# Routed feed-forward: rows gathered in the expert loop through a slot table, and gated answers added onto rows in DRAM

## The chip, the cores and the metric

The kernel runs on one core of one Trainium2 chip. The metric is the device time of one execution in microseconds (us), the median of several. A core has TensorE (PE; PEld is its loading of weights), VectorE (DVE), ScalarE (ACT), GpSimd (POOL), SyncE (SP), which only issues transfers, and 16 DMA engines that all queues share.

## The reference

A decoder of two layers on x [1, 2048, 256] in float32. Layer 0 is a state space block, attention to a context of 1601 rows and a routed feed-forward; layer 1 is self-attention over one batch row, causal attention to the same context and an expert-choice feed-forward. A layer norm follows each. The change is in layer 0's routed feed-forward:

```python
logits = x @ router_W + router_b                  # 8 experts
w, idx = jax.lax.top_k(logits, 2)
gates = one_hot(idx) * softmax(w)                 # [.., 8], two of them not zero
xhat = (x - mean) * rsqrt(var + EPS)
h = xhat[:, :, None, :] * ln_g + ln_b             # per expert
a = gelu(h @ W1 + b1)                             # 256 -> 1024
y = a @ W2 + b2 + x[:, :, None, :]                # 1024 -> 256
out = sum over experts of y * gates
x = layernorm(x + out)
```

So a row becomes x * (1 + g1 + g2) + g1 * answer1 + g2 * answer2.

## The kernel before

`X` holds the 2048 rows in SBUF as 16 tiles of 128 rows by 256; `xT` holds them turned, and after the router has read it the routed stage stores the normed rows in it as `hat`. The stages run one after the other, each in blocks; at the end of a block all engines meet, so a block starts when the slowest of them has ended.

`route_ahead` (L852) has its own block, in which GpSimd zeroes a tile. It hands a list of three transfers to the context stage, which SyncE issues there (L693): the router's weights and bias, and zeroes for `route_slots`, a DRAM buffer of 39 tiles of 128 rows.

`route_to_two` (L903) then has three blocks.

*Routing.* PE makes the logits and turns them (L980, L985). DVE picks the first and second expert of each row, and PE counts with products over 0/1 tiles how many earlier rows chose the same expert (L990 to L996). From this DVE works out for each of the 4096 (row, choice) pairs its slot in a list ordered by expert, in which each expert begins on a tile of 128 slots (L1081 to L1093, `position`), and for each of the 39 slot tiles its expert (L1095 to L1098, `expert`). Meanwhile ACT makes `hat` (L1024) and SyncE loads all of W2, 8 MB (L972).

*Expert loop.* GpSimd scatters the 16 tiles of `hat`, twice each, into `route_slots` with 32 indirect DMAs (L1145). SyncE waits for all of them and then reads slot tiles back one by one into two buffers `rows` (L1151). A step k of the 39 on PE is the first product of tile k+1 (32 products, L1202), the turn of tile k+2 (L1194) and the second product of tile k (16 products, L1213). ACT scales the turned rows (L1236) and applies the GELU (L1244), DVE adds `b2` to the answer (L1264), and SyncE stores it to `route_answers` (L1169) and loads W1 of step k+3 (L1155), the rows of step k+4 and `b2` of step k+2 (L1159). These loops run over pairs of steps with a hardware loop. PE begins the second product of k only when `answer_kept` says that answer k-1 has been kept.

*Combine.* GpSimd gathers the two answers of each row from `route_answers`, 32 indirect DMAs into `combine_got` (L1319). DVE scales `X` by `own`, 1 + g1 + g2 (L1383), adds the two gated answers of each row (L1389, L1393) and takes the statistics for the next norm, four quarters of four tiles each. In the same block the keys and values of layer 1's context attention are made: SyncE loads the context, wk and wv (L1302), PE makes eight units of keys and thirteen of values (L1331, L1338), ACT and DVE cut each key unit into three bfloat16 parts in a ring of four buffers, and SyncE stores them (L1306, four transfers a unit) and the values at the end (L1309). DVE's list puts its cuts between the quarters of the rows:

```python
for q in range(Q):
    for t in tiles: scale X by own
    for n in range(q * (N + 1) // Q, (q + 1) * (N + 1) // Q):
        cut(n)
    dve.wait_ge(fetched[q], 2 * GT * 16)
    for t in tiles: X += gate * got   (twice), then bn_stats
```

The last stage of the kernel, `experts_choose` (L1986), works in another way: it stores the rows to DRAM twice (`choice_rows_in`, `choice_rows_out`), gathers from the first in its loop (L2255), adds weighted answers to the second with an indirect DMA that accumulates (L2268), and reads the sum back into `X` (L2249). Its SyncE loads three weight tiles of 512 KB per expert (L2240).

## Time and profile before

| | |
|---|---|
| median of 3 runs | 2105.62 us (2103.61 to 2112.08) |
| the profiled execution | 2108.11 us |
| its span, first to last instruction | 2106.4 us |
| granted TensorE clock over the span | 0.901 |
| busy: PE, PEld, DVE, ACT, POOL | 83%, 57%, 55%, 42%, 23% |
| routed stage: routing, expert loop block, combine | 820 to 846, 846 to 1186, 1186 to 1243 us |

Times within the profile count from the first instruction. The granted clock is a share of the full 2.4 GHz; 0.5 is the lower level, 1.2 GHz. A shape such as 128x256 f32 is partitions by elements. "x32" is a count. In a timeline each line is the start, the busy time, the engine ("SPq" is SyncE's queue), the line of the kernel, the operation with what it writes and reads, and in brackets how long the engine had been idle and what ended that. The time to landing of a DMA counts from the end of its issue to the arrival of its last part.

### The profile page before, as it was taken

The numbers are of one execution on the slowest core, as the hardware profiler recorded it, in microseconds if no ns is written. First come the engines' busy times: TensorE is split into PE (matmuls) and PEld (weight loads), VectorE is DVE, ScalarE is ACT, GpSimd is POOL, SyncE is SP. The second block draws the span as 40 slices with busy tenths as digits, with TensorE's granted clock in tenths as the row PEclk, the third lists the DMA queues.
The fourth block names the chain that finished last, engine by engine and source line by source line (L and its number), as shares of the span: only waits on it lengthen the run. The fifth ranks groups of instructions, "written<-read, shape, count | busy, mean of one in ns | idle before, by whom it ended". The sixth has DMA issues, their size and how long they took to land. (4 is left out here: it accounts for less than half of the span.)

```text
span 2106.4 us, 31802 instructions
## 1 busy us (share of the span) xinstructions
PE 1741.0 (83%) x10347; PEld 1196.1 (57%) x10348; DVE 1162.5 (55%) x2139; ACT 893.4 (42%) x1640; POOL 492.7 (23%) x351
## 2 busy tenths in 40 slices
PE   5989999999869996099999747699997999932794
PEld 3357777777658994099999534133332333421573
DVE  5457787877644445000000255788886888768413
ACT  2376777776123334043443222056564656420011
POOL 0018888888301110500000323000000000000141
PEclk9789999999989998599999878699998999965697
DMA  2004343333130003355566462500202020020354
GB/s 74 3 16 91 81 94 82 85 81 85 31 134 1 0 0 161 133 177 199 194 197 207 143 155 76 169 26 2 55 3 56 2 56 2 1 80 0 108 167 125
DMA packets 88095, 176.47 MB, mean 84 GB/s; under 512 B 12978, under 2 KB 54412, under 8 KB 82332
## 3 DMA queue, kind: packets, MB, share of 16 engines
q1 hardware_dynamic: 73132, 145.61, 21.7%
q0 software_dynamic: 14848, 29.37, 6.9%
q8 instruction: 67, 1.10, 0.2%
q14 instruction: 48, 0.39, 0.1%
HBM read 122.16 MB, written 36.01 MB: 75 GB/s over the span
## 5 line engine op out<-in xcount | busy, mean ns | idle before, releaser
L1890 DVE TENSOR_REDUCE heads_partial<-heads_round 128x1 f32<-128x401 f32 (+11 forms) x715 | 369.9, 575 | 89.3 <-PE heads_round L1792 51.4
L587 POOL TENSOR_TENSOR mamba_read<-mamba_state,mamba_c_all 128x1024 f32<-128x1024 f32 x128 | 312.5, 2460 | 197.2 <-DVE mamba_state L567 153.6
L1874 ACT ACTIVATE heads_probs<-heads_scores 128x1024 f32<-128x1024 f32 (+4 forms) x296 | 260.3, 918 | 214.9 <-PE heads_scores L1824 107.5
L567 DVE TENSOR_TENSOR_SCAN mamba_state<-mamba_decay,mamba_a_log,mamba_ring 128x512 f32<-128x512 f32 x192 | 232.4, 1264 | 63.5 <-ACT mamba_decay L530 51.6
L1792 PE MATMUL heads_round<-heads_k,heads_q 96*128 96x401 bf16 (+11 forms) x715 | 227.2, 360 | 29.4 <-DVEq L1905 16.2
L530 ACT ACTIVATE mamba_decay<-mamba_dt,mamba_rate 128x512 f32<-128x512 f32 x256 | 184.5, 721 | 63.4 <-DVE mamba_state L567 58.9
L474 PEld LDWEIGHTS mamba_ring<-mamba_diag_b,mamba_x 128*128 128x128 f32 x1536 | 182.4, 192 | 33.9 <-issue 30.9
L1264 DVE TENSOR_TENSOR route_answer<-route_answer_ps,route_b 128x256 f32<-128x256 f32 x39 | 16.6, 424 | 322.0 <-PE route_answer_ps L1213 322.0
L474 PE MATMUL mamba_ring<-mamba_diag_b,mamba_x 128*128 128x128 f32 x1536 | 183.7, 275 | 2.2 <-DVE mamba_state L567 1.5
L1792 PEld LDWEIGHTS heads_round<-heads_k,heads_q 96*128 96x128 bf16 x715 | 63.5, 98 | 214.5 <-DVE heads_partial L1890 148.7
L486 PE MATMUL mamba_y_ps<-mamba_read,ident 128*128 128x512 f32 x384 | 180.5, 593 | 2.3 <-POOL mamba_read L587 2.3
L1821 PE MATMUL heads_scores<-heads_q,heads_k 99*128 99x512 bf16 (+4 forms) x592 | 170.7, 359 | 5.0 <-issue 5.0
L1202 PEld LDWEIGHTS route_hiddenT_ps<-route_rowsT,route_W 128*128 128x128 f32 x1248 | 149.6, 197 | 5.8 <-ACT route_rowsT L1236 2.1
L1202 PE MATMUL route_hiddenT_ps<-route_rowsT,route_W 128*128 128x128 f32 x1248 | 150.2, 280 | 3.2 <-ACT route_rowsT L1236 3.2
L1839 PE MATMUL heads_mixed_ps<-heads_probs,heads_quad_values 128*32 128x512 f32 (+4 forms) x1184 | 142.4, 553 | 0.0
L1213 PE MATMUL route_answer_ps<-route_W,route_hiddenT 128*128 x624 | 141.2, 379 | 0.7 <-DVE route_answer L1264 0.7
L1213 PEld LDWEIGHTS route_answer_ps<-route_W,route_hiddenT 128*128 128x128 f32 x624 | 115.5, 190 | 15.2 <-issue 1.1
L1236 ACT ACTIVATE route_rowsT<-route_turned_ps,route_ln_b,route_ln_g 128x128 f32<-128x128 f32 x78 | 31.4, 453 | 208.3 <-PE route_turned_ps L1194 208.3
L506 ACT ACTIVATE mamba_diag_b<-ident,mamba_b_col 128x128 f32<-128x128 f32 x256 | 99.0, 389 | 47.1 <-PE mamba_ring L474 46.1
L1319 POOL DMA_INDIRECT combine_got<-route_answers,route_position x32 | 31.8, 994 | 309.0 <-POOLq L41 299.5
L486 PEld LDWEIGHTS mamba_y_ps<-mamba_read,ident 128*128 128x128 f32 x384 | 65.8, 191 | 50.1 <-issue 46.4
L567 DVE TENSOR_TENSOR_SCAN mamba_state<-mamba_decay,mamba_ring 128x512 f32<-128x512 f32 x64 | 73.4, 1203 | 31.0 <-ACT mamba_decay L530 24.7
(416 smaller groups left out, 2691.3 us busy)
## 6 DMA issues: line engine op xcount, KB each, us to landing
route_W<-in_L_ffn_W_dram SPq DMA_DIRECT2D x39, 1024.0 KB, 4.9
mamba_c_all<-mamba_spread SPq DMA_DIRECT2D x64, 256.0 KB, 3.4
mamba_inner<-mamba_read POOLq DMA_DIRECT2D x32, 512.0 KB, 5.6
heads_q<-heads_q SPq DMA_DIRECT2D x20, 384.0 KB, 5.9
heads_k<-heads_k SPq DMA_DIRECT2D x20, 300.2 KB, 8.5
route_slots<-route_zero SPq DMA_DIRECT2D x1, 4992.0 KB, 16.5
route_b<-in_L_ffn_b_dram SPq DMA_DIRECT2D x39, 128.0 KB, 2.9
route_rows<-route_slots SPq DMA_DIRECT2D x39, 128.0 KB, 4.6
```

The lines of the kernel that those rows point to most:

```text
L474: last = nc.tensor.matmul(to[:, tb * P:(tb + 1) * P], dtxT(c, tb)[:, m * P:(m + 1) * P], diag_b[k % DIAGS][:, tb, :], start=True, stop=True)
L486: last = nc.tensor.matmul(y_ps[:, m0 + e, :], ident[:], read[p % READS][:, e, :], start=(n == 0), stop=(n == NS - 1), skip_group_check=True)
L530: nc.scalar.activation(decay[u % DECAYS][:], dt[:, m, c * C:(c + 1) * C], ACT.Exp, scale=rate[:, m, n:n + 1]).then_inc(decay_ready, 1)
L567: nc.vector.tensor_tensor_scan(state[p % STATES][:, u % PAIR, :], decay[u % DECAYS][:], ring[:, slot_of_unit[u] % RING, :], carry[:, n, m: ...
L587: nc.gpsimd.tensor_tensor(read[p % READS][:], state[p % STATES][:], c_all[k % 2][:].unsqueeze(1).broadcast_to([P, PAIR, C]), ALU.mult).the ...
L1202: last = nc.tensor.matmul(hiddenT_ps[h][:, f, :], W1[h][:, b, f * P:(f + 1) * P], rowsT[h][:, b, :], start=(b == 0), stop=(b == DB - 1))
L1213: last = nc.tensor.matmul(answer_ps[:, 0:D], hiddenT[h][:, f, :], W2[:, bass.ds(e * FB + f, 1), :].rearrange("p a b -> p (a b)"), start=(f ...
L1792: last = nc.tensor.matmul(to[:, 0:size], queries[h][j][0:ROWS, t * P:(t + 1) * P], keys[h][j][0:ROWS, c0:c0 + size], start=True, stop=not ...
L1821: last = nc.tensor.matmul(scores[p][0:m, e, c:512], keys[h][j][:, k * P:k * P + m], queries[h][j][:, g * GS + c:(g + 1) * GS], start=True, ...
L1839: last = nc.tensor.matmul(mixed_ps[j * VW:(j + 1) * VW, c:512], quad_values[h][0:m, k, j, :], probs[u % 2][0:m, j, c:512], start=(k == 0), ...
L1874: nc.scalar.activation(probs[u % 2][0:m, 2 * p:2 * p + 2, c:512], scores[p][0:m, :, c:512], ACT.Exp, scale=SCALE).then_inc(probs_ready, 1)
L1890: V.reduce_max(partial[:, j * GT + t, c:c + 1], source[:, 0:size], AX_X).then_inc(piece_done, 1)
```

## The change

The slots and the stored answers go. In the routing block SyncE stores `hat` to DRAM (`route_hat`), ACT scales `X` by `own` and SyncE stores that, too (`route_rows_out`, with 128 spare rows behind it). DVE and PE make a table from slot to row: for each pair, a 0/1 vector of its place within a tile (`hot_place`) and its row number and gate, the gate in three bfloat16 parts, at its tile (`info`); 32 bfloat16 products add them up to `found`, from which DVE makes `take` (row to gather), `give` (row to add to; a spare row for an empty slot) and `share` (gate). In the loop GpSimd gathers a tile of `hat` rows by `take`, DVE multiplies the answer by `share`, and GpSimd adds it onto `route_rows_out` by `give`, each such transfer only after the one before has landed. After the loop SyncE reads the rows back to `X` in four transfers. The combine block keeps only the key and value work and the statistics. W2's load moves ahead to the context stage, in place of the zeroing, and the first W1 and b2 loads move to the routing block. SyncE's, GpSimd's and DVE's loops are written out. The programs of PE and ACT in the loop stay. In the routing block DVE has seven small instructions more after the gates: `own`, and the gates' three parts. The diff, cut to its core (of the loop block's SyncE, the removed lines are not shown: its loads of rows and stores of answers):

```diff
 def route_ahead(nc, keep, w):
-    with nc.Block() as block:
-        @block.gpsimd
-        def _(pool):
-            nc.gpsimd.memset(zero[:], 0.0).then_inc(zero_ready, 1)
-            pool.wait_ge(zero_ready, 1)
     ahead = [(rw[:], w["router_W"], router_loaded), (rb[:], w["router_b"], router_loaded),
-             (slots.rearrange("(p j) d -> p j d", p=P), zero[:].unsqueeze(1).broadcast_to([P, NT, D]), slots_zeroed)]
+             (W2[:].rearrange("p (e b) f -> p e b f", e=E), w["W2"], W2_loaded)]
...
 # routing block, sync
-                    sp.dma_start(W2[:].rearrange("p (e b) f -> p e b f", e=E), w["W2"]).then_inc(W2_loaded, 16)
+                    for g in range(GROUPS):
+                        sp.wait_ge(hat_ready, (g + 1) * GT)
+                        sp.dma_start(hat_dram[g * GS:(g + 1) * GS, :].rearrange("(t p) d -> p t d", p=P),
+                                     hat[:, g * GT:(g + 1) * GT, :]).then_inc(stored, 16)
+                    for g in range(GROUPS):
+                        sp.wait_ge(owned, (g + 1) * GT)
+                        sp.dma_start(rows_out[g * GS:(g + 1) * GS, :].rearrange("(t p) d -> p t d", p=P),
+                                     X[:, g * GT:(g + 1) * GT, :]).then_inc(stored, 16)
+                    sp.dma_start(rows_out[S:S + P, :], X[:, 0, :]).then_inc(stored, 16)
+                    sp.wait_ge(expert_ready, 1)
+                    for h in range(2):
+                        load_W1(sp, h, h)
+                        load_b2(sp, h, h)
+                    sp.wait_ge(stored, (2 * GROUPS + 1) * 16)
 # routing block, tensor
+                    for c in range(2 * TILES):
+                        if c % TILES == 0:
+                            pe.wait_ge(info_ready, c // TILES + 1)
+                        last = nc.tensor.matmul(found_ps[:].rearrange("p v n -> p (v n)"), hot_place[:, c, :],
+                                                info[:, c, :, :].rearrange("p v n -> p (v n)"), start=(c == 0), stop=(c == 2 * TILES - 1))
+                    last.then_inc(found_ready, 1)
 # routing block, scalar
+                    act.wait_ge(own_ready, 1)
+                    for t in range(TILES):
+                        nc.scalar.activation(X[:, t, :], X[:, t, :], ACT.Identity, scale=own[:, t:t + 1]).then_inc(owned, 1)
 # routing block, vector
-                        link(V.tensor_reduce(slot1[:], where[:], AX_X, ALU.add))
-                        link(V.tensor_copy(position[:, n, :], slot1[:]))
+                        link(V.tensor_reduce(place[:, n * TILES:(n + 1) * TILES], where[:], AX_X, ALU.add))
...
+                    link(V.tensor_copy(place_i[:], place[:]))
+                    link(V.tensor_scalar(place_i[:], place_i[:], P - 1, None, ALU.bitwise_and))
+                    link(V.tensor_copy(within[:], place_i[:]))
+                    link(V.tensor_tensor(before_it[:], place[:], within[:], ALU.subtract))
+                    for n in range(2):
+                        c = slice(n * TILES, (n + 1) * TILES)
+                        CN, CP, CVN = [P, TILES, NT], [P, TILES, P], [P, TILES, NV, NT]
+                        link(V.tensor_tensor(hot_tile[:, c, :], before_it[:, c].unsqueeze(2).broadcast_to(CN),
+                                             tile_base[:].unsqueeze(1).broadcast_to(CN), ALU.is_equal))
+                        link(V.tensor_tensor(hot_place[:, c, :], within[:, c].unsqueeze(2).broadcast_to(CP),
+                                             places[:].unsqueeze(1).broadcast_to(CP), ALU.is_equal))
+                        V.tensor_tensor(info[:, c, :, :], hot_tile[:, c, :].unsqueeze(2).broadcast_to(CVN),
+                                        values[:, c, :].unsqueeze(3).broadcast_to(CVN), ALU.mult).then_inc(info_ready, 1)
+                    dve.wait_ge(found_ready, 1)
+                    link(V.tensor_copy(found[:], found_ps[:]))
...
 # loop block, gpsimd
-                    pool.wait_ge(slots_zeroed, 16)
-                    for t in range(TILES):
-                        for n in range(2):
-                            nc.gpsimd.indirect_dma_start(slots, bass.IndirectOffsetOnAxis(ap=position[:, n, t:t + 1], axis=0),
-                                                         hat[:, t, :], None).then_inc(scattered, 16)
+                    def gather(k):
+                        if k >= 2:
+                            pool.wait_ge(turned_ready, k - 1)
+                        nc.gpsimd.indirect_dma_start(rows[k % 2][:], None, hat_dram,
+                                                     bass.IndirectOffsetOnAxis(ap=take[:, k:k + 1], axis=0)).then_inc(rows_loaded[k % 2], 16)
+
+                    def give_back(k):
+                        pool.wait_ge(answer_kept, k + 2)
+                        if k:
+                            pool.wait_ge(stored[(k - 1) % 2], (k - 1) // 2 * 16 + 16)
+                        nc.gpsimd.indirect_dma_start(rows_out, bass.IndirectOffsetOnAxis(ap=give[:, k:k + 1], axis=0), answer[k % 2][:], None,
+                                                     compute_op=ALU.add).then_inc(stored[k % 2], 16)
+
+                    for k in range(4):
+                        gather(k)
+                    for k in range(NT):
+                        if k + 4 < NT:
+                            gather(k + 4)
+                        give_back(k)
 # loop block, sync
+                    for k in range(2, NT):
+                        sp.wait_ge(product_ready, (k - 1) * 2)
+                        load_W1(sp, k, k % 2)
+                        if k >= 3:
+                            sp.wait_ge(answer_kept, k - 1)
+                            load_b2(sp, k - 1, (k - 1) % 2)
...
+                    sp.wait_ge(stored[0], (NT + 1) // 2 * 16)
+                    sp.wait_ge(stored[1], NT // 2 * 16)
+                    for g in range(GROUPS):
+                        sp.dma_start(X[:, g * GT:(g + 1) * GT, :], rows_out[g * GS:(g + 1) * GS, :].rearrange("(t p) d -> p t d", p=P)).then_inc(rows_back[g], 16)
 # loop block, vector
-                        nc.vector.tensor_tensor(answer[h][:], answer_ps[:, 0:D], b2[h][:], ALU.add).then_inc(answer_kept, 1)
+                        nc.vector.tensor_tensor(plain[:], answer_ps[:, 0:D], b2[h][:], ALU.add).then_inc(plain_ready, 1)
+                        dve.wait_ge(plain_ready, k + 1)
+                        if k >= 2:
+                            dve.wait_ge(stored[h], k // 2 * 16)
+                        nc.vector.tensor_scalar(answer[h][:], plain[:], share[:, k:k + 1], None, ALU.mult).then_inc(answer_kept, 1)
 # combine block, vector
+                    for q in range(GROUPS):
+                        for n in range(q * (N + 1) // GROUPS, (q + 1) * (N + 1) // GROUPS):
+                            cut(n)
+                        dve.wait_ge(rows_back[q], 16)
+                        for t in range(q * GT, (q + 1) * GT):
+                            tile_stats(nc, constants, X, t).then_inc(stats_left, 1)
```

## Rows read from the trace of the kernel before

**Rows 1.** Busy by stretch: PE, PEld, DVE, ACT, POOL; granted clock, DMA share, GB/s.

```profile
820.00:846.00 26.00, 10.02 (x64) 4.19 (x64) 16.19 (x61) 11.63 (x20) 0.80 (x5) 0.70 0.78 325
937.00:1180.00 243.00, 242.33 (x1665) 227.97 (x1664) 14.43 (x34) 99.86 (x337) 0.00 (x0) 1.00 0.58 191
1186.00:1195.00 9.00, 0.00 (x0) 0.00 (x0) 1.49 (x6) 0.00 (x0) 6.32 (x7) 0.50 0.88 317
1205.00:1235.00 30.00, 19.00 (x61) 12.25 (x59) 26.68 (x71) 8.79 (x23) 17.93 (x18) 0.83 0.91 242
```

**Rows 2.** Timeline from the scatters to the first turn.

```profile
846.73 1.11 POOL L1145 DMA_INDIRECT route_slots<-xT,route_position  x1 [25.15 <-POOLq L41]
...
850.47 0.34 SPq L1159 DMA_DIRECT2D route_b<-in_L_ffn_b_dram  x1
...
886.37 0.97 POOL L1145 DMA_INDIRECT route_slots<-xT,route_position  x1 [0.30 <-issue]
...
890.90 0.69 PE L1194 MATMUL route_turned_ps<-ident,route_rows 128*128 128x128 f32 x2 [53.32 <-DMA route_rows<-route_slots]
```

**Rows 3.** Timeline of the combine block, SyncE and TensorE.

```profile
1183.01 0.42 DVE L1264 TENSOR_TENSOR route_answer<-route_answer_ps,route_b 128x256 f32<-128x256 f32 x1 [3.96 <-PE route_answer_ps L1213]
1186.11 0.35 SPq L1302 DMA_DIRECT2D route_W<-in_contextT_dram  x1
...
1195.20 3.78 PE L1331 MATMUL heads_kproduct<-route_W,heads_wk 128*128 128x512 f32 x4 [12.29 <-DMA heads_wv<-in_L_xattn_w_vT_dram]
...
1204.22 30.94 SPq L1306 DMA_DIRECT2D heads_k<-heads_kparts  x32
...
1243.65 0.35 SPq L2349 DMA_DIRECT2D one_wv<-in_L_attn_wv_dram  x1
```

**Rows 4.** Timeline around the block with the memset.

```profile
590.34 0.31 POOL L865 MEMSET route_zero<- 128x256 f32 x1 [41.49 <-DVEq L862]
591.12 0.34 SPq L2349 DMA_DIRECT2D ctx_contextT<-in_contextT_dram  x1
```

**Rows 5.** Timeline of the routing block, ACT, PE and DVE.

```profile
829.64 7.95 ACT L1024 ACTIVATE xT<-X,route_shift,route_rstd 128x256 f32<-128x256 f32 x16
...
836.04 0.29 PE L990 MATMUL route_prefix<-route_chosen,route_before 128*128 128x128 bf16 x1 [4.79 <-DVE route_chosen L1072]
...
841.46 0.29 DVE L1089 TENSOR_TENSOR route_slot<-route_prefix,route_base 128x128 f32<-128x128 f32 x1
...
843.49 0.48 DVE L1095 TENSOR_TENSOR route_past<-route_iota_n,route_upto 128x312 f32<-128x312 f32 x1
...
844.74 0.18 DVE L1098 CAST route_expert<-route_nth 128x39 int32<-128x39 f32 x1
```

**Rows 6.** DMA issues: out<-in, engine, count, KB each, median us to landing.

```profile
route_W<-in_L_ffn_W_dram SPq DMA_DIRECT2D x39, 1024.0 KB, 4.9
...
X<-choice_rows_out SPq DMA_DIRECT2D x4, 512.0 KB, 7.0
...
choice_rows<-choice_rows_in,choice_token POOLq DMA_INDIRECT x16, 3.3
```

**Rows 7.** Last stage's scatter-adds in two stretches, and its reload: ns, us.

```profile
L2268 POOL DMA_INDIRECT choice_rows_out<-choice_answer,choice_token x12: 1575/1606/1644, 1995.8 to 2057.5; - x12
...
DMA to landing us min/median/max: 4.5/5.8/6.3
...
L2268 POOL DMA_INDIRECT choice_rows_out<-choice_answer,choice_token x4: 1549/1551/1562, 2067.5 to 2081.3; - x4
...
DMA to landing us min/median/max: 3.7/3.8/3.8
...
L2249 SPq DMA_DIRECT2D X<-choice_rows_out x4: 383/504/508, 2085.1 to 2086.6; - x4
```

**Rows 8.** Timeline of one loop step.

```profile
1139.69 0.34 SPq L1155 DMA_DIRECT2D route_W<-in_L_ffn_W_dram  x1
...
1142.57 0.42 DVE L1264 TENSOR_TENSOR route_answer<-route_answer_ps,route_b 128x256 f32<-128x256 f32 x1 [6.82 <-PE route_answer_ps L1213]
```

173 lines of the change are left out of this document (78 added, 95 removed).

## The prediction

> **What bounds the kernel now.** I read the busy times by stretch first [rows 1]. The routed stage runs from 820 to 1245 us in four parts. In the loop, 937 to 1180, TensorE is busy all the time at the full granted clock while the 16 DMA engines are 58% busy: only TensorE's work counts there. After it, from 1205 to 1235, TensorE is busy for 19 of 30 us and the DMA engines 91% of the time.
>
> The timelines say what the gaps around the loop wait for. TensorE's one long wait, 53.32 us, ends at 890.90, when the first tile is read back from the slots. Ahead of that read stand 32 scatters in GpSimd's queue, 1.28 us apart, from 846.73 to 887.3 [rows 2]. After the loop GpSimd issues 32 gathers of the same kind, some 40 us. VectorE may not cut the next keys before it has added the quarter's gathered rows, so the 32 key stores are drawn out from 1204.22 to 1235.2, the value store leaves only then, and the next block starts at 1243.65 [rows 3]. So both lists of 32 are on the path, and the loop's 39 steps are not touched by them.
>
> **The change part by part.** *Launch of the ahead loads.* A block with one memset goes: it started at 590.34 and the next block's first load left at 591.12 [rows 4]. That is -0.8. The W2 load (8.4 MB: it is what fills the stretch from 820 to 846 with 325 GB/s [rows 1]) moves into the context stage, in place of the zeroing of 5 MB. The 200 us from there to the routed block hide it. Without that cover TensorE would wait at its first second product, at most those 26 us. It also leaves the DMA engines free for the new stores.
>
> *The slot table.* VectorE ended its routing list at 844.92. Small instructions there last 0.18 and, linked, follow each other every 0.2 us; wide ones last 0.29 and 0.48 us for 128 and 312 elements [rows 5], that is 0.16 + 0.00104 per element. Seven small ones come in ahead (own weight, split gates) and two casts go: +1.4 - 0.4, so 845.9. Four small ones (tile and place of a slot): 846.7. Then per half one of 624 elements (0.8), one of 2048 (2.3) and one of 3120 (3.4): 6.5, twice, ends at 859.7. Nothing in the profile shows the last, all-bf16, form; if it ran at twice the rate the two would save 3.4 in all, and no row suggests a dearer price.
>
> The Trainium skill (VectorE: DVE Perf Modes, What auto-detection actually checks) says the engine doubles its rate when all tensors are 16-bit with unit step; here one operand is repeated with step 0. By that rule the full 3.4 each stands; without its step condition the sum would be 3.4 us lower. No row shows it.
>
> TensorE does half of its 32 products under VectorE's second half. The last 16 stream 195 columns: 0.16 us each at 1.2 GHz, which is the level nearest the granted 0.70 of this stage and the 0.50 of an idle one [rows 1], so 2.6; the bounds are 1.3 (the other level, 2.4 GHz) and 4.6 (each as long as the 0.29 of one product of 128 columns alone [rows 5]). VectorE reads the table (0.4) and makes eight small steps (1.7): 864.5. The change of block took 844.92 to 846.73 before, so the first gather leaves at 866.3, takes 1.3 to issue and 3.3 to land (the gathers of this size in the last stage [rows 6]): TensorE starts at 870.9 instead of 890.9. That is **-20.0**.
>
> What hides the rest: ScalarE multiplies X by its own weight, 16 times 0.5 us from 840.3 (its list of 16 such took 7.95 [rows 5]), done by 848.3; SyncE's 512 KB stores follow, 7 us to landing like the loads of that size [rows 6], so all rows are in DRAM by 857. Behind them SyncE queues two W1 and two b2 loads, all four issued 5.6 us after the routing list before [rows 2], so by about 855, and landed by 862. SyncE is the last to be ready only if this slips by more than 3 us; the gather would then wait for it.
>
> *The loop.* A step lasts 7.24 us, VectorE's idle 6.82 and its addition of 0.42 [rows 8]. TensorE's and ScalarE's lists stay. VectorE gets one multiply, 0.35, after its addition; TensorE asks for the kept answer only half a step later, after its next first product. GpSimd per step: one gather, 1.0, and one scatter-add, 1.6, plus two gaps of 0.3: 3.2 of 7.24. SyncE loses two of its four transfers per step. The new wait is that of scatter-add k for scatter-add k-1, and queued behind it on GpSimd are the next gathers, whose tiles are wanted two steps later. The cycle is 0.3 (wake) + 1.6 + 0.3 + landing. In the last stage the landing took 3.8 with the DMA engines otherwise idle, but 4.5 to 6.3 beside weight loads [rows 7]. Cycle: 6.0 or up to 8.5 against 7.24. In the loop W1 is issued at 1139.69 and lands 4.9 later [rows 6, 8]. The answer, added at 1142.57, is kept at 1143.4 with the new multiply, so the scatter-add's bytes move from about 1145.6 on, and the next W1 is due at 1146.9, its bytes about 1 us later: the larger part falls between two W1 loads. I take 0 for the loop; the price if it doesn't hold is the rival below.
>
> *The loop's end.* Before, answer 38 was kept at 1183.43 [rows 3], and answer 37 4.4 earlier, a second product and an addition. The multiply comes into both, +0.35 and +0.7: kept at 1179.4 and 1184.1. Scatter-add 37 wakes, issues and lands by 1179.4 + 6.0 = 1185.4; only then may 38 start, and it lands at 1191.3. SyncE then issues four loads of X (0.38 and three of 0.5 [rows 7]) and the block ends: next block at 1193.8 instead of 1186.11. **+7.7**. Nothing hides it.
>
> The Trainium skill (DMA: Bandwidth & Descriptors, Anatomy of one DMA, SWDGE path) gives 2.0 us plus bytes over 436 GB/s for a plain move, 2.3 for such a tile as an estimate. This trace has 3.8 for a scatter-add alone; by the page the two at the end would cost 3 us less, so the sum would be -24.
>
> *The combine block.* Its context loads took 1186.11 to 1195.20 beside seven gathers, at 317 GB/s [rows 1, 3], 2.85 MB. Now 2.1 MB of them stand behind what is left of X's 2 MB, about 1.6 MB: 0.85 MB more, **+2.5** (0 if they overlap fully, 6.6 if X goes wholly ahead). From TensorE's start to the next block it took 48.45 [rows 3]. Without the gathers VectorE cuts each unit when its product is there, and what is late next are the stores themselves: 4.8 MB of keys and 1.6 of values at 242 GB/s [rows 1] are 26.5 after the first store at +9.0, and some 1.5 to land: 37. The ring of four buffers, each free again only when its unit's stores have landed, adds about 1. I take 38: **-10.5** (at worst -5, if the ring and not the gathers paced half of it).
>
> *Sum:* -0.8 - 20.0 + 0 + 7.7 + 2.5 - 10.5 = **-21.1**. The profiled execution took 2108.1 us (span 2106.4), so it would take 2087.0; against the median of 2105.6, 2.5 lower, it is 2084.5.
>
> **The rivals.** (a) *The scatter-adds become the loop's bound* and the kernel ends slower. Each waits for the one before; if every one lands in 6.0 us, between the median of 5.8 and the longest of 6.3 beside weight loads [rows 7], the cycle is 8.2, 0.95 above the step, times 38: +36, in sum +15, 2120 us. It decides from a landing of 5.0 us on, averaged over the loop, and costs more than the whole gain from 5.6 on. For it: 12 of the 16 in the trace landed in 4.5 to 6.3. Against it: those started inside a 1.5 MB load, here 1 MB is issued once per step and mostly done by then; a scatter-add that slips behind a W1 load lands after it, once per step, and VectorE asks only for the one two steps back, so the slip does not grow.
>
> (b) *The gain at the end isn't there.* The DMA engines are 91% busy there; if X's reload goes wholly ahead (+6.6 instead of 2.5) and the stores pace the block (-5 instead of -10.5), the sum is -11.5: 2094.
>
> (c) *The table is cheaper:* bf16 products at double rate (-3.4), TensorE at the upper level in its 16 (-1.3), and VectorE's cut chain down to the byte floor (-1): about -27, 2078.
>
> **How the numbers follow.** Forecast 0.66; (a) 0.08; (b) 0.15; (c) 0.11. The forecast's own terms move by -3.4/+2 (table), +/-1.5 (landing), -2.5/+4 (reload), -1/+5 (combine), seldom all one way: 2078 to 2092. Leaving out (a) and the tails of (b) and (c), the range is 2074 to 2097. A measurement of this kernel can tell about 0.5%, 10.5 us, from no change. Faster by more than that: forecast, (c) and half of (b), 0.85; within it: half of (b) and the lightest form of (a), 0.08; slower 0.07.
>
> **What would show it.** TensorE's first wait ends some 20 us earlier after the routing list (near 870); VectorE's list there is about 20 us longer, with 3.4 us for each of two products. The step stays at 7.24; if (a) holds it reads 8 or more and VectorE waits for a DMA. Between the last answer and the next block lie 10 us instead of 2.7. The key stores are issued within 20 us instead of 31. Wrong it would be if the loop's step grew, if SyncE's stores ended after the table, or if the combine block stayed at 48 us.

## The result, and the profile after

The changed kernel takes 2077.33 us (median of 4 executions, 2074.56 to 2082.09) against 2108.85 us for the one before (median of 4, 2103.61 to 2117.37): a ratio of 0.985, 95% interval 0.981 to 0.989. It is faster. A later series of the same two kernels gave 0.9868 (0.9852 to 0.9885), with the narrower interval, and it is the figure of the size used here: about 28 us. The profiled executions have spans of 2076.3 and 2106.4 us, 30.1 apart.

The forecast was 2084.5 us, a sum of -21.1. The direction and the place of the gain were right; below it turns out that the routed stage gave about 23 us and that some 5 us came from a stage whose code nobody had touched.

The timeline of the changed kernel from the table to the first products of the loop (start, duration, engine, line, operation, tiles; in brackets the idle time before it and what ended it):

```profile
845.59 0.18 DVE L1159 CAST route_expert<-route_nth 128x39 int32<-128x39 f32 x1
...
849.96 3.41 DVE L1173 TENSOR_TENSOR route_info<-route_hot_tile,route_values 128x3120 bf16<-128x3120 bf16 x1
...
853.42 2.79 PE L1042 MATMUL route_found_ps<-route_info,route_hot_place 128*128 128x195 bf16 x16 [16.38 <-DVE route_info L1173]
...
856.45 3.41 DVE L1173 TENSOR_TENSOR route_info<-route_hot_tile,route_values 128x3120 bf16<-128x3120 bf16 x1
859.91 2.80 PE L1042 MATMUL route_found_ps<-route_info,route_hot_place 128*128 128x195 bf16 x16 [3.70 <-DVE route_info L1173]
...
864.78 0.20 DVE L1184 TENSOR_TENSOR route_share<-route_share,route_found 128x39 f32<-128x39 f32 x1
866.75 1.10 POOL L1225 DMA_INDIRECT route_rows<-route_hat,route_take  x1 [44.43 <-POOLq L41]
868.16 1.00 POOL L1225 DMA_INDIRECT route_rows<-route_hat,route_take  x1 [0.30 <-issue]
869.74 0.69 PE L1262 MATMUL route_turned_ps<-ident,route_rows 128*128 128x128 f32 x2 [7.03 <-DMA route_rows<-route_hat,route_take]
...
871.54 5.85 PE L1270 MATMUL route_hiddenT_ps<-route_rowsT,route_W 128*128 128x128 f32 x32 [1.12 <-ACT route_rowsT L1304]
...
879.63 3.84 PE L1270 MATMUL route_hiddenT_ps<-route_rowsT,route_W 128*128 128x128 f32 x32 [2.03 <-ACT route_rowsT L1304]
```

It answers to [rows 2, 5]. TensorE's one wait of 53.32 us has become three, 16.38, 3.70 and 7.03, with the table's products between them, and its first turn is at 869.74 instead of 890.90. VectorE's part came out within 0.2 us: routing list to 845.8 (845.9 in the prediction), table's inputs complete at 859.9 (859.7); the first gather left at 866.75 (866.3).

The timeline of the same kernel from the last answer to the next stage answers to [rows 3]:

```profile
1156.12 1.57 POOL L1232 DMA_INDIRECT route_rows_out<-route_answer,route_give  x1 [5.47 <-DVE route_answer L1337]
...
1159.74 0.42 DVE L1333 TENSOR_TENSOR route_plain<-route_answer_ps,route_b 128x256 f32<-128x256 f32 x1 [3.90 <-PE route_answer_ps L1281]
1160.20 0.35 DVE L1337 TENSOR_SCALAR route_answer<-route_plain,route_share 128x256 f32<-128x256 f32 x1
1160.84 1.56 POOL L1232 DMA_INDIRECT route_rows_out<-route_answer,route_give  x1 [3.15 <-DVE route_answer L1337]
1164.49 2.04 SPq L1255 DMA_DIRECT2D X<-route_rows_out  x4
1169.56 0.35 SPq L1366 DMA_DIRECT2D route_W<-in_contextT_dram  x1
...
1178.16 3.78 PE L1388 MATMUL heads_kproduct<-route_W,heads_wk 128*128 128x512 f32 x4 [18.45 <-DMA heads_wv<-in_L_xattn_w_vT_dram]
...
1187.67 22.57 SPq L1370 DMA_DIRECT2D heads_k<-heads_kparts  x32
...
1220.42 0.36 SPq L2389 DMA_DIRECT2D one_wv<-in_L_attn_wv_dram  x1
```

From the last answer to the next block it is now 9.8 us (3.1 before), and the 32 key stores go out in 22.57 us (30.94 before). Scatter-add 38 did not wait for 37: its wait was ended by VectorE. Between the fourth load of X, issued by 1166.53, and the next block's first load at 1169.56 lie 3.0 us in which no engine works (the DMA engines still move X). That gap was not in the prediction.

The loop, by stretch (us; PE, PEld, DVE, ACT, POOL busy; granted clock, DMA share, GB/s), beside [rows 1], and the scatter-adds in it, beside [rows 7]:

```profile
937.00:1150.00 213.00, 213.00 (x1474) 200.92 (x1474) 23.34 (x60) 87.05 (x294) 73.52 (x57) 1.00 0.67 195
```

```profile
L1232 POOL DMA_INDIRECT route_rows_out<-route_answer,route_give x39: 1552/1586/1637, 888.3 to 1160.8; - x39
...
DMA to landing us min/median/max: 3.8/4.3/4.6
```

TensorE is busy all the time; its answers come every 7.24 us (1039.33, 1046.57, 1053.82) as in [rows 8], and VectorE never waits for a DMA.

To compare profiles, the next table cuts each into pieces that carry no offset from the stages before: from the context stage's first load (591.12 in [rows 4]) to TensorE's first turn, to the first answer, to the last answer, to the first key product, to the next stage's first load (1243.65 in [rows 3]); their sum; and the stage behind, from there to the choice stage's first load.

```
                 turn  answer   loop  to key  combine    sum   behind
before          299.8    19.8  272.3    12.2     48.4  652.5    613.9
 again (e14)    298.9    17.7  272.3    12.2     47.2  648.3    615.0
W2 ahead (e1)   299.8    19.7  272.3    12.5     49.0  653.3    616.5
after           278.5    17.4  272.6    18.4     42.3  629.2    607.5
 again (e12)    278.0    17.5  272.6    19.4     40.8  628.2    611.3
buffers (e13)   278.4    17.5  272.5    19.5     40.8  628.7    611.6
table only (e2) 277.2    19.4  272.2    12.3     48.4  629.5    613.9
reload (e3)     278.4    17.4  272.6    18.2     43.0  629.6    607.2
busy start (e5) 280.2    17.1  272.5    19.2     38.6  627.6    609.6
gather (e7)     279.2    17.5  272.5    19.0     39.6  627.8    609.2
adds next (e9)  278.6    17.5  272.5    10.2     38.9  617.7    612.2
both (e10)      278.6    17.5  272.6     1.6     44.3  614.6    608.8
unread (e11)    278.5    17.5  272.6    20.6     43.6  632.8    610.8
twice (e4)      278.3    17.5  351.6    33.4     41.0  721.7    614.1
```

Up to the first turn and in the loop the same code gives the same number within 0.9 us. From turn to first answer the kernel before varies by 2.1 us, and the combine block by 1 to 4 us between kernels whose code there is the same.

### The profile page after: what moved, and what is told of

The parts are those of the page before. It is cut to its first block and busy times, and to the rows that moved or that the text cites. A ratio compares the mean times of both kernels' runs of the same rounds, so it can differ in the third digit from the quotient of the medians.

```text
span 2076.3 us, 31545 instructions
## 1 busy us (share of the span) xinstructions
PE 1742.6 (84%) x10379; PEld 1196.0 (58%) x10380; DVE 1176.4 (57%) x2152; ACT 899.7 (43%) x1656; POOL 530.9 (26%) x371
## 5 line engine op out<-in xcount | busy, mean ns | idle before, releaser
L1333 DVE TENSOR_TENSOR route_plain<-route_answer_ps,route_b 128x256 f32<-128x256 f32 x39 | 16.6, 425 | 263.9 <-PE route_answer_ps L1281 263.9
L1232 POOL DMA_INDIRECT route_rows_out<-route_answer,route_give x39 | 61.9, 1586 | 136.5 <-DVE route_answer L1337 136.5
```

## Experiments

**W2 early, nothing else (e1).** The kernel before, with the W2 load behind the zeroing in the context stage's list:

```diff
-    sp.dma_start(W2[:].rearrange(...), w["W2"]).then_inc(W2_loaded, 16)      # routing block
+    (W2[:].rearrange(...), w["W2"], W2_loaded)]                              # route_ahead's list
```

> The kernel before, with one thing of the change: the W2 load stands in the list of the context stage, behind the zeroing, and no longer in the routing block. The theory on record (200 us hide it and nothing waits for it): the same time as before within 3 us, TensorE's first turn still at about 891, the scatters still 1.28 us apart. Rival: the 8.4 MB beside the routing were what the stages around it paid for (the DMA engines were 85% busy there), and the faster tail of the changed kernel comes from it: 5 to 8 us faster than before. A second rival: zeroing and W2 together are late for the context stage or the routing, and it is slower.

Measured: 2112.48 us, ratio 1.0007 (0.9993 to 1.0021). Moving it is worth nothing, though it empties the DMA engines in the routing block, where the stretch of [rows 1] reads now:

```profile
820.00:846.00 26.00, 10.04 (x64) 4.21 (x64) 16.65 (x62) 11.62 (x20) 0.81 (x5) 0.71 0.01 2
```

325 GB/s have become 2, and no engine's busy time fell for it: the cover named in the prediction holds.

**The table alone (e2).** The changed kernel, but answers go unweighted to a buffer by slot and are gathered in the combine block as before:

```diff
-    nc.gpsimd.indirect_dma_start(rows_out, ...give[:, k:k + 1]..., answer[k % 2][:], None, compute_op=ALU.add)
+    sp.dma_start(answers[k * P:(k + 1) * P, :], answer[k % 2][:])
...
+    nc.gpsimd.indirect_dma_start(got[:, 2 * t + n, :], None, answers, ...position[:, n, t:t + 1]...)   # x32, combine block
```

> The changed kernel with the front half alone: TensorE's table and the gathers in the loop stay, but the answers go unweighted to a buffer by slot and the combine block gathers 32 tiles and adds them by gate, as before the change. By the sum on record the back half (loop's end +7.7, reload +2.5, combine -10.5) is worth -0.3: so this kernel takes 2077 within 3 us, the same as the changed one, with about 3 us from the last answer to the next block and 57 us for the combine block. The table is 1 us shorter at its end as well. Rival: the scatter-adds are a real part of the gain (key stores out sooner, X ready sooner, and the 7 us that the later stages gained in the profile), and this kernel is 7 to 10 us slower than the changed one.

Measured: 2084.54 us, ratio 0.9882 (0.9860 to 0.9904). The routed stretch is 629.5 us against 629.2 and 628.2. So the front half gives the whole gain of this stage, and the scatter-adds give back at the loop's end (+6.1 and +7.1 in "to key") what they save in the combine block (-6.1 and -7.7). The total is nevertheless 4 to 7 us above the changed kernel's two medians, so the forecast of 2077 within 3 us missed and the rival's 7 to 10 us was nearer. But by the table at most 1.3 us of it lie in the stretch and 2.6 to 6.4 in the stage behind; why that stage was longer in this profile is not shown.

**The reload behind the context loads (e3).** SyncE's wait for the last scatter-adds and its four loads of X go into the next block:

```diff
     for to, what in ((keysT, context), (wk[:], w_kT), (wv[:], w_vT)):
         sp.dma_start(to, what).then_inc(loaded, 16)
+    sp.wait_ge(given[0], ...); sp.wait_ge(given[1], ...)
+    for g in range(GROUPS):
+        sp.dma_start(X[:, g * GT:(g + 1) * GT, :], rows_out[...]).then_inc(rows_back[g], 16)
```

> The changed kernel, but the wait for the last scatter-adds and the four loads of X stand in the combine block, behind its three context loads. Theory: the reload's 2 MB ahead of the change of block cost the 2.0 us of their issue, the wait for scatter-add 38 (1.9 us) and the 3.0 us between the last load and the next block's first: the block starts at about 1162.8 instead of 1169.6 and, as the reload fits between the context loads and the first key store, everything behind it is 6 to 7 us sooner: 2070.5. Rival: the 2 MB only move: beside the key stores, with the DMA engines 91% busy, they cost there what they save here, and the time is that of the changed kernel, 2077. If the 3.0 us are a fixed price of this change of block and not of the loads in the queue, the gain is 4 us.

Measured: 2079.89 us, ratio 0.9862 (0.9839 to 0.9885), stretch 629.6: nothing gained, and not because of what the rival said. The block began no sooner at all. Its timeline:

```profile
1157.43 0.42 DVE L1329 TENSOR_TENSOR route_plain<-route_answer_ps,route_b 128x256 f32<-128x256 f32 x1 [3.90 <-PE route_answer_ps L1277]
...
1158.52 1.56 POOL L1232 DMA_INDIRECT route_rows_out<-route_answer,route_give  x1 [3.15 <-DVE route_answer L1333]
1167.24 0.34 SPq L1362 DMA_DIRECT2D route_W<-in_contextT_dram  x1
```

Again 9.8 us from the last answer to the block, though SyncE has nothing left to do. The rows of the line that opens the loop block name who was late. In the changed kernel:

```profile
L1219 PEldq DRAIN  x1: 2713/2713/2713, 1157.0 to 1157.0; - x1
L1219 DVEq DRAIN  x1: 387/387/387, 1160.2 to 1160.2; - x1
L1219 POOLq DRAIN  x1: 8239/8239/8239, 1160.6 to 1160.6; - x1
L1219 SPq DRAIN  x1: 122/122/122, 1166.6 to 1166.6; - x1
```

and in the kernel with the later reload:

```profile
L1219 POOLq DRAIN  x1: 8239/8239/8239, 1158.3 to 1158.3; - x1
```

At the end of a block each engine drains, and the next block starts after the slowest. GpSimd's drain, queued behind scatter-add 38, ends 8.24 us later, 6.4 us after that instruction's own 1.56 us, and long after the scatter-add has landed. It takes 8.07 to 8.24 us in all seven kernels whose loop block ends in this way. In the table-only kernel the drain behind the last gather takes 7.26 us, so it does not need the adding; but it begins at 1129.9, 29 us ahead of the last answer, and the next block starts 3.1 us after that answer.

The trace of the kernel before had such a drain as well. The last stage, whose scatter-adds the prediction took its prices from, ends its loop block like this:

```profile
L2235 POOLq DRAIN  x1: 7245/7245/7245, 2079.2 to 2079.2; - x1
...
L2235 SPq DRAIN  x1: 122/122/122, 2087.2 to 2087.2; - x1
```

GpSimd's drain is over at 2086.4 and SyncE, with its reload, only at 2087.3. The drain cost nothing there, and so it did not show as a wait.

**Each scatter-add twice (e4).** Each answer is added twice, so the kernel's output is another. This prices rival (a), and the landing itself:

```diff
+    for again in range(2):
+        if again:
+            pool.wait_ge(stored[k % 2], k // 2 * 32 + 16)
         nc.gpsimd.indirect_dma_start(rows_out, ..., compute_op=ALU.add).then_inc(stored[k % 2], 16)
```

> The changed kernel with each scatter-add issued twice, the second after the first has landed (each answer is then added twice; nothing else is changed). GpSimd then carries two cycles of wake, issue and landing a step, and the step shows the cycle itself. Theory now: the landing counts from the start of the issue, 4.3 us in the changed loop, so a cycle is 0.3 + 4.3 + 0.3 = 4.9, two are 9.8, plus 0.3 to 0.5 for the wake on the answer and the gather of 1.0 between: the step goes from 7.24 to 10.5 to 11.5 us, +125 to +165 us in all. By the sum on record (issue 1.6 and then a landing of 3.8 to 5.8, a cycle of 6.0 to 8.0) two cycles are 12 to 16 and the step 13 to 17: +220 to +370 us. If the landings stay as short as the step allows them to hide, under 3 us, the step is under 9.

Measured once: 2175.85 us, stretch 721.7, +92.5 over the changed kernel. The step went from 7.24 to 9.25 us (351.6 over 38), less than the 10.5 to 11.5 and the 13 to 17 forecast, and the landings are not under 3 us either. The 78 scatter-adds start from 886.6 to 1253.1, one per 4.76 us:

```profile
L1235 POOL DMA_INDIRECT route_rows_out<-route_answer,route_give x78: 1551/1552/1637, 886.6 to 1253.1; - x78
...
  DMA route_rows_out<-route_answer,route_give: 133.0, 42
...
DMA to landing us min/median/max: 3.7/4.0/5.4
```

A cycle of scatter-add, landing and wake costs 4.8 us on average in this loop, the gathers between them included, not 6.0 to 8.5. Against a step of 7.24 that leaves 2.5 us. GpSimd's drain at the end of this kernel's loop took 4.39 us instead of 8.24, so its length is not fixed.

**TensorE busy before the first tile (e5).** Five and seven products of 256 columns, with results that go nowhere, fill its waits; VectorE times two 16-bit products in its idle time:

```diff
+    for n in range(7):
+        nc.tensor.matmul(answer_ps[:, 0:D], W2[:, n, 0:P], W2[:, n, :], start=True, stop=True)
     turn(0, 0)
...
+    nc.vector.tensor_tensor(m_out[:], m_small[:].unsqueeze(2).broadcast_to([P, 16, 5, NT]), m_b[:], ALU.mult)
+    nc.vector.tensor_tensor(m_out[:], m_a[:], m_b[:], ALU.mult)
```

> The changed kernel with TensorE kept busy ahead of the first tile: 5 products of 256 columns behind the 32 of the table and 7 at the head of the loop block, while it would wait for the first gather anyway; their results go nowhere. Theory (the clock at the loop's start follows what TensorE did before): the first hidden product, 5.85 us at a granted clock of 0.67, comes down towards 3.8, and the routed stretch gets 1.5 to 2 us shorter, the time itself 2075 to 2077. Rival: the 7 products end after the gather has landed, and the gain is eaten. Second, VectorE, which is idle until the first answer, makes two products of 3120 elements of 16 bits: one with a repeated operand as in the table (theory: 3.4 us, one element per cycle as in the table), one with both operands packed (1.7 if only the repeated operand kept it at the single rate, 3.4 if all such products run at it).

Measured: 2078.79 us, ratio 0.9859 (0.9833 to 0.9885). Its timeline:

```profile
870.31 3.81 PE L1276 MATMUL route_hiddenT_ps<-route_rowsT,route_W 128*128 128x128 f32 x32 [1.11 <-ACT route_rowsT L1311]
...
872.49 1.82 DVE L1339 TENSOR_TENSOR route_m_out<-route_m_small,route_m_b 128x3120 bf16<-128x3120 bf16 x1
...
874.35 1.78 DVE L1341 TENSOR_TENSOR route_m_out<-route_m_a,route_m_b 128x3120 bf16<-128x3120 bf16 x1
...
876.66 5.47 PE L1276 MATMUL route_hiddenT_ps<-route_rowsT,route_W 128*128 128x128 f32 x32 [2.33 <-ACT route_rowsT L1311]
```

The first hidden product did come down from 5.85 to 3.81 us, but the second, after a pause of 2.33 us, went up from 3.84 to 5.47. The granted clock (behind TensorE, PEld, DVE, ACT and POOL busy) is 1.00 through the first and falls to the lower level within the second:

```profile
870.30:874.10 3.80, 3.79 (x34) 3.80 (x34) 3.69 (x3) 1.64 (x3) 0.12 (x1) 1.00 0.12 35
...
878.00:880.00 2.00, 2.00 (x11) 2.00 (x11) 0.00 (x0) 0.00 (x0) 0.00 (x0) 0.50 0.58 242
```

From turn to answer only 0.3 us are gained, and the first turn comes 1.7 us later, the five products in the routing block (3.83 us) standing ahead of the change of block. The theory of the clock is only half right: what TensorE did before moves the slow product, it does not remove it. The stretch of 627.6 us, at the edge of the gain forecast, comes from the combine block, where this kernel changes nothing.

VectorE's answer is sharp, and not the one forecast for the repeated operand (3.4). With the repeat in an outer dimension the 3120 elements take 1.82 us, packed 1.78; in the table, where `hot_tile` is repeated in the same outer dimension and `values` along the innermost, 3.41. So the repeat along the innermost dimension is what costs the double rate. The Trainium skill (VectorE: DVE Perf Modes, What auto-detection actually checks) wants 16-bit tensors with step 1 or -1; read as the step of the innermost dimension, all three rows agree.

**The first gathers early (e7).** The first two gathers stand in the routing block, right behind the list of tokens:

```diff
     link(V.tensor_copy(take[:], real[:]))
+    dve.sem_inc(take_ready, 1)
...
+    pool.wait_ge(hat_stored, GROUPS * 16)
+    pool.wait_ge(take_ready, 1)
+    for k in range(2):
+        nc.gpsimd.indirect_dma_start(rows[k][:], None, hat_dram, ...take[:, k:k + 1]...)
```

> The changed kernel with the first two gathers issued in the routing block, as soon as the list of tokens is written and ahead of the last five small VectorE instructions and the change of block. Two theories. By the sum on record the gather leaves at about 864.1 instead of 866.75, and TensorE starts at 867.1 instead of 869.7: 2.6 us gained, O 2075. By what the first experiments showed at the loop's end (GpSimd's drain at the end of a block holds until 2 to 6 us after its last indirect transfer was issued, and all engines wait for it) the block now ends not before 868 to 872, and the gain is gone: TensorE's first turn between 869 and 873, the time 2077 to 2081.

Measured: 2081.72 us, ratio 0.9856 (0.9826 to 0.9886). Counted from the context stage's first load, the gather left 1.8 us sooner (273.7 instead of 275.5) and the first turn came 0.7 us later (279.2 instead of 278.5). The line that opens its routing block shows why:

```profile
L998 PEldq DRAIN  x1: 2782/2782/2782, 863.6 to 863.6; - x1
L998 POOLq DRAIN  x1: 4045/4045/4045, 868.6 to 868.6; - x1
L998 DVEq COMPARE_BRANCH  x1: 41/41/41, 868.7 to 868.7; - x1
L998 DVEq DRAIN  x1: 10/10/10, 868.9 to 868.9; - x1
```

GpSimd's drain held the block until 872.7, 2.0 us after the second gather was issued at 870.73, and TensorE's turn at 873.78 waited for the change of block and no longer for the data. A saving of 2.6 us was forecast from the issue times; the drain ate it, as the second theory on record had it.

**The last two scatter-adds in the next block (e9).** The drain's theory as an improvement: GpSimd issues 37 and 38 in the combine block, SyncE waits for them behind its context loads and then reloads X:

```diff
-    give_back(k)
+    if k < NT - 2:
+        pool.wait_ge(answer_kept, k + 2)
+        give_back(pool, k)
...
+    @block.gpsimd                                  # combine block
+    def _(pool):
+        for k in range(NT - 2, NT):
+            give_back(pool, k)
```

> The changed kernel with its last two scatter-adds and the reload of X moved into the combine block (GpSimd issues 37 and 38 there, SyncE waits for them behind its three context loads). Theory: the 7.2 us between the end of scatter-add 38's issue and the next block are GpSimd's drain, which at the end of a block waits for the indirect transfers behind it; with none recent, the block starts some 3.1 us after TensorE's end, as before the change and in the kernel with the table alone: 6.7 us sooner, and as the reload still fits before the first key stores, the routed stretch (from the context stage's first load to the next stage's first load) is 622.5 us instead of 629.2, the time about 2070. Rival: the combine block becomes longer by what its start gains, because 37, 38 and the reload now end later against the stores and the statistics: the stretch stays at 628 to 630.

Measured: 2072.08 us, ratio 0.9823 (0.9799 to 0.9847), stretch 617.7, 4.8 below the forecast: the block starts 1.5 us sooner than forecast, and the combine block is 3.4 us shorter than in the changed kernel's first profile, about as much as it varies by itself. Its drain at the loop block's end and its timeline:

```profile
L1225 POOLq DRAIN  x1: 8066/8066/8066, 1149.3 to 1149.3; - x1
...
1160.15 0.42 DVE L1330 TENSOR_TENSOR route_plain<-route_answer_ps,route_b 128x256 f32<-128x256 f32 x1 [3.90 <-PE route_answer_ps L1278]
...
1161.71 0.34 SPq L1363 DMA_DIRECT2D route_W<-in_contextT_dram  x1
...
1170.17 1.56 POOL L948 DMA_INDIRECT route_rows_out<-route_answer,route_give  x1 [6.24 <-DMA route_rows_out<-route_answer,route_give]
...
1173.95 2.03 SPq L1367 DMA_DIRECT2D X<-route_rows_out  x4
...
1178.91 22.77 SPq L1371 DMA_DIRECT2D heads_k<-heads_kparts  x32
```

The drain is as long as before, 8.07 us, but it stands behind scatter-add 36 and is over at 1157.4, ahead of the last answer. The block starts 1.6 us after that answer instead of 9.8, and "to key" falls from 18.4 to 10.2. Against e3 (18.2), which has the reload in the same place, only the two scatter-adds differ. Scatter-add 38 now waits 6.24 us for 37 behind the context loads, and X is reloaded at 1173.95, still ahead of the first key store: that is hidden.

**Both (e10).** The same, and the context with its two weights is loaded in the loop's last steps, into buffers of its own:

```diff
+    for to, what in ((keysT[:], context), (wk[:], w_kT), (wv[:], w_vT)):
+        sp.dma_start(to, what).then_inc(loaded, 16)
     sp.wait_ge(answer_kept, NT - 1)                # loop block
```

> The same as the kernel with its last two scatter-adds in the combine block, and the context, wk and wv are loaded during the loop's last three steps into buffers of their own, where the DMA engines are at 67% and less. Theory: TensorE starts its key products 0.5 us after the block begins instead of 9, all key stores follow 8.5 us sooner, and the stretch is 614 us, the time about 2062. Rival: with the start gone the 38 us of stores are what counts, and the reload of X falls beside them: 3 to 5 us of the 8.5 remain, 2065 to 2067. A third: 2.1 MB beside W1's last load delay the last products, and nothing is left.

Measured: 2067.85 us, ratio 0.9806 (0.9782 to 0.9831), the fastest here; its interval overlaps e9's, and only the profiles tell the two apart. TensorE starts 8.6 us sooner than in e9, but the stretch is only 3.1 us shorter: the key stores begin behind the reload of X and take 26.52 us instead of 22.77. The first rival came closest (3 to 5 us, 2065 to 2067). That the stretch of 614.6 is the theory's 614 is chance: it started from 622.5 for e9, and that was 4.8 too much.

**Unread gathers (e11).** 32 gathers of 128 KB in the combine block, for which no engine but GpSimd waits:

```diff
+    for t in range(2 * TILES):
+        nc.gpsimd.indirect_dma_start(got[:, t, :], None, hat_dram, ...take[:, t:t + 1]...)
```

> The changed kernel with 32 gathers of 128 KB in the combine block, as many and as large as those the change removed, into a buffer that no engine reads; VectorE's list stays that of the changed kernel. It tells what drew the key stores out before the change (30.9 us for the 32, 22.6 after it). The theory on record (VectorE may not cut the next keys before it has added a quarter's gathered rows): with nobody waiting for the gathers, the 32 stores stay within 21 to 25 us. Rival (the 4 MB of gathers stood beside the stores on DMA engines that are 91% busy): they take 29 to 32 us again, and the stretch is 6 to 8 us longer than in the changed kernel.

Measured: 2088.78 us, ratio 0.9909 (0.9888 to 0.9930). The key stores:

```profile
1192.17 24.95 SPq L1371 DMA_DIRECT2D heads_k<-heads_kparts  x32
```

24.95 us: at the upper end of what the theory on record allowed, 2.4 to 3.9 above the unaltered kernel's 22.57 and 21.04, and 6.0 below the 30.94 of before. So of the 8 to 10 us by which the stores were drawn out, 6 were VectorE's and the rest the bytes. The stretch grew by 3.6 to 4.6.

This kernel takes two things off VectorE at once, the wait for the gathers and the arithmetic on them. The trace of the kernel before tells them apart. The first line is the stretch of its key stores, busy times as in [rows 1]; the second VectorE's waits for gathered rows, in all, how many, and the longest:

```profile
1204.22:1235.16 30.94, 19.79 (x65) 12.93 (x63) 27.46 (x73) 9.39 (x24) 18.43 (x18) 0.83 0.90 237
```

```profile
DVE X L1389 <- DMA combine_got<-route_answers,route_position: 2.9, 2, 2.5
```

VectorE worked for 27.46 of the 30.94 us and waited for gathered rows for 2.9. In the changed kernel it works for 11.89 us in the same stretch, as ScalarE does the scaling and the DMA the adding. So it was mostly VectorE's work that held the stores up, and only for a small part the gathers' arrival.

**The changed kernel again (e12).** No edit.

> The changed kernel once more, unaltered, for a second profile and more executions beside the next one. The routed stretch (from the context stage's first load to the next stage's first load) was 629.2 us, and in its three nearest relatives 629.6, 627.6 and 627.8: 626 to 631 is expected. The stage behind it (to the choice stage's first load) was 607.5, against 613.9 before the change. Theory: that difference belongs to the single execution, and this profile can give anything from 607 to 614, the executions 2073 to 2083. Rival: the stage behind is really some 5 us shorter in kernels with the scatter-adds: 606 to 610 again.

Measured: 2080.40 us, ratio 0.9868 (0.9852 to 0.9885); stretch 628.2, stage behind 611.3. Both lie in the theory's ranges (607 to 614 for the stage behind, 2073 to 2083 for the executions), and 611.3 is above the rival's 606 to 610.

**The old buffers kept in DRAM (e13).** The changed kernel with `slots` and `answers` allocated and one tile of each written:

```diff
+    slots = nc.dram_tensor("route_slots", [NT * P, D], F32).ap()
+    answers = nc.dram_tensor("route_answers", [NT * P, D], F32).ap()
```

> The changed kernel with the two buffers in DRAM that the kernel before had (5.1 MB each, one tile of each written once), so that everything allocated after them lies where it lay before the change. Theory (the layout in DRAM has no part in it): the same as the unaltered changed kernel beside it, within 2 us, 2075 to 2081. Rival (the key and query buffers of the stage behind lie better without the two): 4 to 6 us slower than the unaltered one, and the stage behind at 613 to 616 us.

Measured: 2080.82 us, ratio 0.9879 (0.9858 to 0.9899), stage behind 611.6. So the place that these two buffers take up in DRAM is not what shortens the stage behind.

**The kernel before again (e14).** No edit.

> The kernel before the change once more, unaltered. The stage behind the routed one (from its first load to the choice stage's first load) lasted 613.9, 616.5 and 613.9 us in the three profiles of kernels that gather the answers back, and 607.2 to 612.2 (614.1 once) in the ten with scatter-adds, though its code is the same. Theory: these are single executions of one spread, and this profile can as well give 608 to 612. Rival: kernels without the scatter-adds really are some 4 us longer there: 613 to 617 again. The routed stretch is 652 to 654 in both.

Measured: 2108.55 us, ratio 0.9999 (0.9985 to 1.0013), stage behind 615.0: the rival's number. The stretch is 648.3, below the 652 to 654 expected of it and 4 to 5 us below the two others, about half of it between first turn and first answer (17.7 instead of 19.8).

**What the stage behind does.** The 4.5 us between its mean in the three profiles with the code of before (615.1) and in the eleven with the table (610.6) have one large part, though the ranges touch (613.9 to 616.5 and 607.2 to 614.1). Behind its fourth group of query loads, up to the next small store, the three take 32.6, 33.0 and 33.1 us, the eleven 24.8 to 29.4, the table-only kernel among these with 28.4 although its whole stage takes 613.9. TensorE's timeline there, in the kernel before:

```profile
1595.88 0.61 PE L1821 MATMUL heads_scores<-heads_q,heads_k 99*128 99x512 bf16 x1 [4.97 <-issue]
...
1603.10 0.57 PE L1792 MATMUL heads_round<-heads_k,heads_q 96*128 96x470 bf16 x1 [5.97 <-issue]
```

and in the changed one:

```profile
1569.46 0.61 PE L1861 MATMUL heads_scores<-heads_q,heads_k 99*128 99x512 bf16 x1 [4.83 <-issue]
```

"issue" is time in which TensorE waited for nothing that the profile shows. All fourteen profiles have the first gap there (4.7 to 5.4 us). The second, of 6 us, stands in the three with the code of before alone (5.97, 6.01, 5.73), and in none of the eleven others. TensorE's list ahead of it is longer by the table's 32 products since the change, so that the same code lies elsewhere in its instruction stream. That the gaps are the engine waiting for its next instructions is a possible reading, but no run here shows it: none moved that code and left the rest as it was.

## Why the prediction was right in direction and short in size

By its own terms, in the means of the two profiles after against the three with the code of before:

*Launch, -0.8.* Right: the gap between the statistics' end and the context load went from 1.7 to 0.9 us. W2's move costs nothing (e1).

*Slot table, -20.0.* Measured -21.2 (299.5 to 278.3). VectorE's and TensorE's parts were right within 0.5 us, both info products at the single rate (3.41) and the 16 products at 2.80 us (2.6 taken). The term mis-sized is the gather: "1.3 to issue and 3.3 to land". The landing counts from the start of the issue, and not from its end as is said ahead of the prediction: 866.75 to 869.74 is 3.0 in all, and the 1.3 was counted twice. The trace of the kernel before had shown it [rows 7]: the last scatter-add starts at 2081.3, lands 3.8 later, and the reload that waits for it starts at 2085.1.

*From turn to answer, not in the sum.* Measured 17.45 against 19.8, 19.7 and 17.7. The first two hidden products took 6.51 and 5.47 us in the profile before, 5.46 and 3.84 in its repetition, 5.85 and 3.84 after the change. The granted clock (0.50 is 1.2 GHz, 1.00 is 2.4) was 0.57 from 890 to 900 and 0.83 from 900 to 910 before; after the change 0.67 from 868 to 880 and 1.00 from then on. The kernel before shows both, and the table-only kernel, 19.4 from turn to answer, has the slow form again (6.32 and 5.46). So this is not surely the change's, and e5 did not turn it into a gain.

*Loop, 0.* Right, but for +0.3 at its end, where the last second product waits for the multiply of answer 37. The step stayed at 7.24. But the reason was given too narrowly: the cycle is 4.8 us (e4), as the landing of 3.8 to 4.6 holds the 1.6 of issue. Rival (a) was priced from landings with the issue added on top and "decides from a landing of 5.0": counted as the profile counts, it decides from about 6.6, and nothing in the loop came near. Its chance of 0.08 rested on the issue counted twice.

*The loop's end, +7.7, and the reload, +2.5.* Together 10.2, measured +6.6 (12.3 to 18.9). The parts are wrong in both directions. Scatter-add 38 did not wait for 37, and was in DRAM by 1164.49, 3.9 us after answer 38 was kept, where 7.2 were reckoned: again the issue counted twice, for each of the two. Instead GpSimd's drain, which no term had, kept the next block back until 1169.56, and moving SyncE's wait and the reload out of the way (e3) changed nothing, while moving the two scatter-adds as well (e9) took 8 us off. That the 10 us from the last answer to the next block, named as a sign, were met with 9.8 is luck: another wait fills them. The reload did not lengthen the context loads: TensorE started 8.6 us after the block did, against 9.1 before. Between 1165 and 1170, in the drain's shadow, the DMA engines moved 282 GB/s, 1.4 of the 2 MB.

The Trainium skill (DMA: Bandwidth & Descriptors, Anatomy of one DMA, SWDGE path) gives 2.0 us plus bytes over 436 GB/s, an estimate of 2.3 for this tile. The gather landed 1.9 us after the end of its issue and scatter-add 38 no more than 2.1 us after it, so that figure was nearer to these rows than the 3.3 and 3.8 put behind the issue in the sum. From the start of the issue, as the profile counts, the two took 3.0 and at most 3.7 us, and the plain scatters of the kernel before 2.4 in the median.

*The combine block, -10.5.* Measured -6.7 (48.2 to 41.5). The stores go out in 21 to 23 us (20 were named as the sign), so VectorE was what paced them (e11: 6 of the 8 to 10 us), though by its work and not, as the prediction has it, by waiting for the gathers (2.9 us). Behind them the values land more slowly: 9.7 and 10.2 us from their last issue to the next block, 7.5 to 9.0 in the three before. It is the term with the largest error, within the bounds given.

*Sum.* The terms of the back half, predicted at -0.3, give -0.1 in the stretch; the front gives -21.2 and, counting the start of the loop, up to -22.8. The whole stretch went from 651.4 to 628.7, -22.7. The remaining 5 us of the measured 28 are the stage behind. The prediction had no term there, since no line of it changes.

## What to carry to other kernels

A landing in such a profile counts from the start of the issue; whoever adds the issue again makes every serial chain too long, and a rival too likely. Ask of each block's end which engine drains last: behind its last indirect transfer GpSimd drained for 4 to 8 us here, and where that is the last to end it holds back all engines, whatever SyncE does; with the last two moved the next block began 8 us sooner. And when two halves of a change are forecast to cancel, run one alone: here the table gave all that the stage gained, and the scatter-adds paid off only after their end was moved.

## What the runs showed of the hardware

- GpSimd's drain at the end of a block with indirect transfers ended 6.3 to 6.5 us after the last one's issue behind the changed loop (8.07 to 8.24 us in seven kernels), 6.1 us after it behind the last gather of the table-only loop (7.26), 3.6 us after it in the last stage of the kernel before (7.25), 2.6 us after it when each scatter-add was doubled (4.39), and 2.0 us after it behind two gathers (4.05). What sets it between these was not found.
- A 16-bit product of 3120 elements with a repeated operand takes 1.82 us when only an outer dimension repeats and 3.41 when the innermost does in one of its operands.
- A scatter-add of 128 KB that waits for the one before has a cycle of 4.76 us on average in a loop that moves 158 GB/s (e4).
- A gap of 6 us in TensorE's "issue", in a stage that nobody changed, stands in all three profiles with the code of before and in none of the eleven with the table. The 5 us of this result that are not the routed stage's lie in that stage; that the gap is their cause is not shown, and a profile of the changed stage alone would not have shown them at all.
